# Banded attention: softmax maxima and sums move into one eight-column place per PSUM bank, and VectorE takes 252 of 512 tokens of each difference

**Profile.** One profiled execution on the slowest core, in us unless ns is written; L12 is line 12 of the kernel. 1 busy time (PEld: TensorE's weight loads), 2 busy tenths in 40 slices (PEclk: granted clock), 3 DMA queues, 4 the chain that ended last, 5 costly groups with the idle time before them and its releaser, 6 DMA issues. The chain is left out here.

```text
span 3676.6 us, 62797 instructions
## 1 busy us (share of the span) xinstructions
PE 2896.3 (79%) x21631; PEld 2110.9 (57%) x21631; DVE 2649.2 (72%) x4819; ACT 1659.8 (45%) x1678; POOL 1836.4 (50%) x1054
## 2 busy tenths in 40 slices
PE   4499999519999549999974996678778778777499
PEld 4399999506666449999963982123223223223398
DVE  7577777547766657777757656688888888878565
ACT  1133232101111113333322227999998999998032
POOL 4433333450000443333345008999999999998100
PEclk9999999758988569999976998899999989999699
DMA  5445455220000145555543000020321312303300
GB/s 202 138 168 175 167 172 170 88 73 1 1 0 1 48 136 168 175 167 175 167 118 87 3 0 29 1 64 18 70 47 36 70 24 53 75 7 74 90 24 23
DMA packets 241193, 303.67 MB, mean 83 GB/s; under 512 B 99013, under 2 KB 203753, under 8 KB 234985
## 3 DMA queue, kind: packets, MB, share of 16 engines
q1 hardware_dynamic: 214972, 246.06, 22.8%
q0 software_dynamic: 19456, 53.77, 4.3%
q10 hardware_dynamic: 6576, 1.37, 0.2%
HBM read 224.57 MB, written 72.37 MB: 81 GB/s over the span
## 5 line engine op out<-in xcount | busy, mean ns | idle before, releaser
L2136 POOL TENSOR_TENSOR window_pair<-window_feat 128x1056 f32<-128x1056 f32 x512 | 1118.0, 2236 | 46.9 <-PE window_pW L2003 34.6
L2091 ACT ACTIVATE window_pair<-window_pair,tables_offset 128x2048 f32<-128x2048 f32 x512 | 996.6, 1998 | 42.6 <-POOL window_pair L2136 23.8
L2003 PE MATMUL window_pW<-window_pair,tables_reduce 128*32 128x512 f32 x4096 | 567.3, 636 | 194.1 <-ACT window_pair L2091 178.6
L2196 DVE TENSOR_TENSOR window_pair<-window_feat,window_pB 128x992 f32<-128x992 f32 x512 | 600.7, 1182 | 62.2 <-PE window_pW L2003 61.3
L73 POOL TENSOR_TENSOR moe_experts_w2l<-moe_experts_w2s,moe_experts_w2h 128x2048 fp32r<-128x2048 f32 x64 | 295.2, 4613 | 607.9 <-DVE moe_experts_w2h L68 607.9
L80 PE MATMUL moe_experts_pY<-moe_experts_w2h,moe_experts_hTh 128*128 128x256 f32 (+1 forms) x1536 | 441.6, 287 | 24.4 <-DVE moe_experts_yo L691 24.3
L639 ACT ACTIVATE moe_experts_h<-moe_experts_pH,moe_experts_b1T 128x308 f32<-128x308 f32 x512 | 256.8, 518 | 445.4 <-PE moe_experts_pH L82 413.8
L82 PE MATMUL moe_experts_pY<-moe_experts_w2h,moe_experts_hTl 128*128 128x256 f32 (+1 forms) x1536 | 432.1, 281 | 0.0
L81 PE MATMUL moe_experts_pY<-moe_experts_w2l,moe_experts_hTh 128*128 128x256 f32 (+1 forms) x1536 | 431.7, 281 | 0.0
L68 DVE CAST moe_experts_hTh<-moe_experts_h 128x308 fp32r<-128x308 f32 x512 | 199.4, 390 | 243.0 <-ACT moe_experts_h L639 243.0
L2003 PEld LDWEIGHTS window_pW<-window_pair,tables_reduce 128*32 128x32 f32 x4096 | 91.0, 112 | 416.2 <-ACT window_pair L2091 278.3
(11 more groups left out here) (297 smaller groups left out, 5728.6 us busy)
## 6 DMA issues: line engine op xcount, KB each, us to landing
moe_experts_w1s<-in_L_ffn_w_dram SPq DMA_DIRECT2D x64, 1024.0 KB, 5.0
moe_experts_w2s<-in_L_ffn_w_dram SPq DMA_DIRECT2D x64, 1024.0 KB, 5.4
window_wide<-window_band SPq DMA_DIRECT2D x64, 512.0 KB, 6.2
moe_experts_xr<-xe SPq DMA_DIRECT2D x64, 256.0 KB
ye<-moe_experts_yo POOLq DMA_DIRECT2D x64, 256.0 KB, 5.3
window_band<-window_prob SPq DMA_DIRECT2D x32, 512.0 KB, 4.8
xe<-moe_route_zeros SPq DMA_DIRECT2D x9, 1024.0 KB, 16.3
moe_experts_b2s<-in_L_ffn_b_dram SPq DMA_DIRECT2D x64, 128.0 KB, 5.0
```

What stands on the lines that cost most here:

```text
L2003: last = nc.tensor.matmul(pW[q * FT:(q + 1) * FT, b, :], wt["reduce"][:, k].rearrange("p two h k -> p (two h k)"), pair[st % RING][:, q, : ...
L2091: nc.scalar.activation(pair[st % RING][:], pair[st % RING][:], ACT.Gelu, bias=wt["offset"][:, st:st + 1]).then_inc(s["gelu_ready"], 1)
L2136: nc.gpsimd.tensor_tensor(pair[st % RING][:, :, DVE_TOKENS:GW], feat[p][:, :, st + 1 + DVE_TOKENS:st + 1 + GW], feat[p][:, :, W + DVE_TOKE ...
L2196: nc.vector.tensor_tensor(pair[st % RING][:, :, 0:DVE_TOKENS].rearrange("p (b q) t -> p b q t", q=HALF), feat[p][:, :, st + 1:st + 1 + DVE ...
```

**Timings so far.**

| What | us |
|---|---|
| median of three runs (lowest, highest) | 3681.19 (3672.45, 3684.29) |
| profiled execution: time, span | 3678.22, 3676.6 |
| GpSimd differences, 512 instructions, first start and last start | 2225.1, 3380.6 |
| busy in 2804 to 2948 (144 us): TensorE, VectorE, ScalarE, GpSimd | 113.78, 124.47, 133.94, 137.76 |

**Computes.**

```python
strain = disp_win - disp[:, :, :, None, :]           # 64 differences per token and head
fused = strain @ strain_fused_w.T + strain_fused_b   # 32 features
bond_feats, damage_feats = (fused[..., :BD], fused[..., BD:])
bond_logits = (gelu(bond_feats + pos_feat) @ bond_out_w.T)[..., 0]
damage = jax.nn.sigmoid((gelu(damage_feats) @ damage_out_w.T)[..., 0] + damage_out_b)
logits = jnp.where(cmask, bond_logits - damage * 10.0, -jnp.inf)
weights = jax.nn.softmax(logits, axis=-1)            # over the 64 places
out = jnp.einsum('bhtw,bhtwd->bhtd', weights, val_win)
```

**Patch.** Each head's maximum, and later its sum, is now written as 2 x 8 values, eight columns in each of the two PSUM banks, in the same place. That leaves room for 252 tokens of base features per feature group. VectorE takes four tokens more in each of the four feature groups, and GpSimd four fewer (260). The subtraction of the maximum and the multiplication by the reciprocal sum are now two instructions each, one for the eight heads of each bank. Waits are added because maxima and sums share their place, and in the last group the sums come two steps later.

```diff
--- before.py
+++ after.py
@@ -1831,7 +1831,7 @@
     RING = 6
     QUAD = H // NG
     TILE_STEPS = 2 * NG
-    DVE_TOKENS = 248
+    DVE_TOKENS = 252
     HALF = NG // 2
     BAND = 2 * W
 
@@ -1860,7 +1860,15 @@
         pY, pO = ph.ps("pY", [P, 512]), ph.ps("pO", [P, NG, P])
         base = pB[:, :, 0:HALF * DVE_TOKENS].rearrange("p b (q t) -> p b q t", q=HALF)
         rstd_at = D
-        top, total = (pB[:, b, HALF * DVE_TOKENS:HALF * DVE_TOKENS + H] for b in range(2))
+        per_head = pB[:, :, HALF * DVE_TOKENS:HALF * DVE_TOKENS + H // 2]
+
+        def halves(ap):
+
+            return ap.rearrange("p w (b h) k -> p w b h k", b=2)
+
+        def of_head(b):
+
+            return spread(spread(per_head[:, b, :], 1, NW), 3, KW)
 
         names = ("zeros_ready", "band_zeroed", "setup", "rstd_ready", "xn_ready", "xT_in_psum", "xnT_ready", "f_in_psum", "f_ready",
                  "halo_ready", "base_ready", "shifted", "v_in_psum", "v_ready", "diff_dve", "diff_pool", "gelu_ready",
@@ -2229,13 +2237,17 @@
                                 dve.wait_ge(s["masked"], after(0))
                             dve.wait_ge(s["logit_ready"], after(NW * g - 1))
                             dve.wait_ge(s["soft_step"], after(2 * t - 1))
-                            nc.vector.tensor_reduce(top, bond.rearrange("p w h k -> p h w k"), AX.XY, ALU.max
+                            dve.wait_ge(s["prob_step"], after((3 * GT * (g - 1) if main else 3 * (t - 1)) - 1))
+                            nc.vector.tensor_reduce(per_head, halves(bond).rearrange("p w b h k -> p b h w k"), AX.XY, ALU.max
                                                     ).then_inc(s["soft_step"], 1)
                         else:
                             dve.wait_ge(s["soft_step"], after(2 * t))
-                            nc.vector.tensor_tensor(bond, bond, spread(spread(top, 1, NW), 3, KW), ALU.subtract
-                                                    ).then_inc(s["soft_step"], 1)
-                    prob_from = PROB if main else SOFT + KW
+                            for b in range(2):
+                                last = nc.vector.tensor_tensor(halves(bond)[:, :, b], halves(bond)[:, :, b], of_head(b),
+                                                               ALU.subtract)
+                            last.then_inc(s["soft_step"], 1)
+                    prob_from = PROB if main else SOFT + KW + 2
+                    k = (st - prob_from) % KW
                     if tail and prob_from <= st < prob_from + GT * KW and k < 2:
                         j = (st - prob_from) // KW
                         t = GT * (g - 1) + j
@@ -2243,16 +2255,19 @@
                         if k == 0:
                             dve.wait_ge(s["exp_ready"], after(t))
                             dve.wait_ge(s["prob_step"], after(3 * t - 1))
-                            nc.vector.tensor_reduce(total, bond.rearrange("p w h k -> p h w k"), AX.XY, ALU.add
+                            dve.wait_ge(s["soft_step"], after((2 * GT * g if main else min(2 * (t + 2), 2 * GT * g)) - 1))
+                            nc.vector.tensor_reduce(per_head, halves(bond).rearrange("p w b h k -> p b h w k"), AX.XY, ALU.add
                                                     ).then_inc(s["prob_step"], 1)
                             dve.wait_ge(s["prob_step"], after(3 * t))
-                            nc.vector.reciprocal(total, total).then_inc(s["prob_step"], 1)
+                            nc.vector.reciprocal(per_head, per_head).then_inc(s["prob_step"], 1)
                         else:
                             dve.wait_ge(s["prob_step"], after(3 * t + 1))
                             dve.wait_ge(s["prob_stored"], landed(t - 1))
-                            nc.vector.tensor_tensor(prob[:].rearrange("p h (w k) -> p w h k", k=KW), bond,
-                                                    spread(spread(total, 1, NW), 3, KW), ALU.mult
-                                                    ).then_inc(s["prob_step"], 1)
+                            probs = halves(prob[:].rearrange("p h (w k) -> p w h k", k=KW))
+                            for b in range(2):
+                                last = nc.vector.tensor_tensor(probs[:, :, b], halves(bond)[:, :, b], of_head(b), ALU.mult)
+                            last.then_inc(s["prob_step"], 1)
+                    k = st % KW
                     item = head_quad(g, p, st - WIDE - COPY_LAG, tail, rest)
                     if item:
                         gt, _, j, q = item
```

**Outcome.** The edit hardly moved the run time (-0.46%).

| | before | after |
|---|---|---|
| median of six runs each (lowest, highest), us | 3676.98 (3672.27, 3684.29) | 3660.97 (3655.78, 3664.5) |
| ratio, with its 95% interval | | 0.9954 (0.9937 to 0.9970) |
| profiled span, us | 3676.6 | 3662.3 |
| first GpSimd difference to the end of the last, us | 2225.08 to 3382.57: 1157.5 | 2224.59 to 3367.73: 1143.1 |

The kernel is 16.0 us faster. In the profiled pair the span falls by 14.3 us and the stretch of the differences by 14.4 us, so in that pair the rest of the program has no part in it.

What follows compares the result with a forecast made beforehand. GpSimd was to set the pace for somewhat more than half of a group, with three engines almost level; 0.8 us in each of seven groups plus 2.2 us in the first gave 8 us, so 3673 us, range 3659 to 3687.

Steps and rivals of the forecast that it cites:

- GpSimd's saving per step: Banded attention: 16 of GpSimd's 1056 elements removed, 34 ns a step, at most 17 us over 512 steps.
- VectorE's cost: Banded attention: 19 ns a step, 10 us, plus eight split instructions a group at 0.1 us each, some 6 us.
- the sum: 0.8 us in each of seven groups plus 2.2 us in the first: 8 us gained.
- The rival: Extra VectorE work wholly on copy, transpose, tanh, GELU: up to 16 us added, about 3692 us; slower by over 0.3%: 0.09.
- 0.8 us in each of seven groups: Groups with softmax: 1.3 us from GpSimd's shorter steps, less about 0.5 us for the crowded VectorE.
- the 37 steps in which GpSimd sets the pace: Somewhat more than half of a group: about 37 steps at 34 ns save 1.3 us.
- a charge for VectorE: About 0.5 us a group taken off the saving, for the crowded VectorE where a group begins.
- the 2.2 expected: First group, which has no softmax: a gain of 2.2 us.

Runs made afterwards that it cites:

- a broad filling: Zero-adding matmuls in steps 1 to 12, before the copy wait and during the exponentials, added to the kernel before: 3695.04 us, ratio 1.0048.

**Why the prediction was right or wrong.**

The prediction said faster by 8 us, to 3673 us, with a range of 3659 to 3687, and gave the largest chance, 0.57, to a change within 0.3%. The kernel went from 3676.98 to 3660.97 us, ratio 0.9954 (0.9937 to 0.9970). The direction held, and so did the range, with 2 us to spare at its lower end; the size was half of what was measured, and a change within 0.3% did not come.

**The main cause is GpSimd's load: sixteen fewer elements in each of 512 differences.** With VectorE left at 252 tokens but GpSimd made to subtract 1056 elements again, into padding, the kernel took 3680.47 us against 3678.34 before (1.0013, 1.0002 to 1.0024): all of the gain was gone. With the new place for maxima and sums kept, but 248 tokens, it took 3680.83 us. The shorter differences save time in two ways, by GpSimd's pace and by TensorE's clock, which in the profile after stays at its upper level in three places where it had fallen.

**GpSimd's saving per step was sized right.** The prediction worked out 34 ns by proportion. Runs of 27 differences went from 59.94 to 59.09 us, 31 ns each; the first group's 57 went from 126.00 to 124.15 us, 32 ns each. The Trainium skill's "GPSIMD Engine Reference" (3.1 Elementwise — side-by-side cycle accounting) gives about 2.6 cycles an element for an operation with two inputs, by which 16 elements at its 1.2 GHz would be 35 ns, an estimate from that page; the trace is a little below it.

**VectorE's cost was sized a little too high, and was rightly kept small in the sum.** Its difference grew from 1182 to 1199 ns (19 were expected), and a halved pair costs 0.07 us more, not 0.1. The rival, that VectorE's extra work lies wholly on the chain from its copy to TensorE's transposes and ScalarE's tanh and GELU and makes the kernel slower, 3692 us, did not come: the kernel that had all of that work and none of GpSimd's saving was 0.13% slower than before, and so was the one with 248 tokens, which had the halved instructions but not the longer differences.

**The step that failed was "0.8 us in each of seven groups".** The stage runs eight groups of 64 steps, and the prediction let the shorter difference count only in the 37 steps in which GpSimd sets the pace, less a charge for VectorE. GpSimd's waits on the ring of six buffers it took as fixed, and TensorE's clock had no term. The first group, which has no softmax, gained 1.9 us of the 2.2 expected. Groups 3, 4 and 6, which kept their kind, gained 0.4, -0.1 and 0.6 us, somewhat less than 0.8. But at the start of groups 2, 5 and 7 TensorE's clock fell to 1.2 GHz in the kernel before: the four matmuls of a step (eight records) took 1.76 us in place of 1.04, and GpSimd waited 2.13 us for its buffer instead of 0.5. Groups 2 and 5 were 146.3 and 146.4 us long where groups 3 and 6 took 143.8 and 144.0. The changed kernel's profile has that fall in group 4 alone, as the kernel before had it too. Groups 2, 5 and 7 give 9.6 of the 14.4 us by which the stretch of GpSimd's differences shrank in the profiles, where the sum had 2.4.

**That the clock carries part of the gain was tested; how much is not settled.** Thirteen small matmuls a group that add zero, put where TensorE idled just before the fall, made the kernel before 0.13% faster (3670.87 against 3676.32 us; 0.9987, 0.9977 to 0.9997), and left the changed kernel at 3661.96. So by the times about 9 of the 16 us remain when the clock is held up at that place in both, and 5 to 7 us go by way of the clock; the intervals leave each share open by some 4 us. By the profiles of the same pair only 4.7 of those 14.4 us remain, and the added matmuls moved other falls besides. That the 9 us are close to the 8 that were predicted does not show that the sum was right: in the two kernels with added matmuls, groups 2, 3, 5 and 6 together were no shorter with 1040 elements than with 1056.

**What stays open** is why the fall comes in one group and not in the next, after nearly the same idle of TensorE (1.91 us with a fall, 1.91 and 1.93 us without). In the profiles of three kernels that gave GpSimd 1056 elements, without added matmuls, the fall stood at the start of 8 of the 15 groups 2, 3, 5, 6 and 7; in the one profile with 1040 it stood at none of the five. But with many added matmuls, spread over the group, the kernel with 1040 elements had it in groups 5 and 6. Without a fall the groups' length differs little, 143.2 to 143.5 us with 1040 elements against 143.8 to 144.2 us with 1056. That the shorter step keeps the clock up by this small shift in time is argued, not shown.

**What to carry to other kernels.**

When three engines are level, look at what a few nanoseconds a step do to the waits between them, not only at the pace of the slowest: here the three groups in which the wait for a free buffer went from 2.13 to 0.73 us held 9.6 of the 14.4 us of the profiled gain. Look for such waits where a loop starts over: a ring of six over 64 steps is only four deep in steps 0 to 3, and there GpSimd had to wait for TensorE's last step of the group before. Compare like stretches of one trace with each other first; groups of 143.8 and 146.4 us in the profile before showed, ahead of any change, that something other than the amount of work set their length. To test an idle engine's clock, fill the very gap ahead of the slow stretch, as that engine runs it, and no more: a broad filling cost the kernel before 17 us. Then read the rest of the group too, since even thirteen small matmuls moved the falls further on.

**What the runs showed of the hardware.**

With thirteen matmuls a group whose moving data are all zero, ten of them in an idle of 1.9 us, the next matmuls ran at 1.04 us where they had taken 1.76; the granted clock of that stretch (the third figure after its length) was 1.00 in place of 0.64:

```profile
2516.90:2521.20 4.30, 4.30 (x54) 1.00 0.02 4
```

The clock fell after an idle of 1.91 us with gaps of 0.2 to 0.7 us before it in one group, and stayed at its upper level after an idle of 1.91 us with like gaps in the next. And the halving of eight VectorE instructions a group costs 0.07 us each by the rows, or 3.7 us over seven groups. The kernel with it and 248 tokens took 3680.83 us against 3678.34 (1.0013, 1.0002 to 1.0025); that the halving is the reason, and not the added waits or another place of the falls, is not shown.
